# Two groups' weighted sums side by side in an attention and feed-forward kernel on one core

## The chip, the cores and the metric

The kernel runs on one core of a Trainium2 chip. Its time is device microseconds, from one launch that computes the whole batch. The kernel before takes 3255.9 us (median of 3 runs, 3255.81 to 3256.03).

## The reference

32 elements of 512 tokens with 256 features, float32, go through two layers. The first normalises, then does attention with 16 heads of 16 features, an output projection, a residual and layer norm, a feed-forward block of 1024 (lin1, exact gelu, lin2) and another layer norm. The softmax runs over the axis of the *queries*:

```python
scores = jnp.einsum('bthd,bshd->bhts', q, k) * softmax_scale
attention = jax.nn.softmax(scores, axis=-2)
post = jnp.einsum('bhts,bshd->bthd', attention, v)
post = jax.nn.gelu(post, approximate=False) / math.sqrt(S)
```

So each key has its own maximum and its own sum of exps, and the sum can be put onto the rows of `v`. The second layer normalises again, computes a router's logits over 8 experts, takes the softmax and the two best, and multiplies one feed-forward block (`w1`, tanh gelu, `w2`), which all experts share, by the sum of the two weights made to add to one. Both layers add their input.

## The kernel before

Every engine has an instruction stream of its own, written out by hand; semaphores tie them together. A turn of the outer loop (`body(i)`) works on several elements at once: the projections Q, K, V of element i+1, the attention of element i (`cur`), the second half of the feed-forward block (lin2) of element i-1 (`prv`), and router and expert block of element i-2 (`old`). Turns 3 to 29 run in a hardware loop; those before and after are written out with the parts that exist. Element 0's turn has no lin2 and no router part, the last element's (31) has no projections.

A turn has two stages. In the **score stage** an element's 64 tiles of scores (a head and 128 keys by 512 queries) are made in 16 groups of 4. For tile t: TensorE makes the scores in one of four PSUM banks (`scores`, L513); VectorE finds the negated maximum (`find_max`, L973); ScalarE writes the exp to one of 12 slots of `E` and the row's sum to `Z` (`exp`, L793). `scores(t)` waits for exp t-4, which frees the bank. When a group's four exps are done, GpSimd (`scale_v`, L1281 and L1288) takes the power -1 of the sums and writes the scaled rows of `v` to `vpad`, of which there are two in turn, so it waits for the weighted sum of group gr-2. Then TensorE adds the group's **weighted sum** (`add_pv`, L529): four matmuls into four strips of 32 partitions of the bank `pv`, which use the array as four tiles of 128x32 (128\*32 in the rows); in float32 each is two passes, so a group is 8 recorded matmuls. Exp t of a group waits for the sum of the group three before it (`E` has 12 slots). The last group's rows are scaled by VectorE (`scale_last`), and its sum is added in the next stage.

Between the scores TensorE gets other work, at places that a table `PLACES` gives as (group, place): place 0 lies behind the group's first score, 1 behind the third, 2 behind the fourth; a group's line holds the scores of the group after it (`scores(4 * gr + 4 + j)`). The work comes in pieces: F (lin2, 16 pieces of 6 matmuls, the last two with 2 bias matmuls more), Q (projection of queries and keys, 8 pieces), V (4), N (transposes for the router and expert block, 2) and R (the router's logits, 16 matmuls of 16 columns). Two F and two Q pieces go ahead of the groups (`FIRST`). The streams of ScalarE and VectorE follow the same table through `place_behind`, which puts the copies, low parts and the reduction of the logits a few tiles later. Weights and activations are split into a high and a low part, so most products are three matmuls; GpSimd makes the parts for lin2 (`lin2_split`, L1260 and L1262), two `hs` slots in turn, before the groups that `SPLIT_AT` names. Each split waits for the piece of lin2 that frees its slot.

In the **second stage** TensorE runs the expert block (`ffn1`, `ffn2`), the output projection, and lin1.

Of the kernel before, what the change touches and what calls it, by code (L numbers as in the profile page):

```python
# [18 lines left out]
def reached(eng, sem, count):  # L19

    if not (isinstance(count, int) and count <= 0):
        eng.wait_ge(sem, count)


def build(nc, x, wqk, wv, wo, w1, w2, f1, f2, wr, bqk, bl1, bf1, rows, shift, gb, ln1c, ident_in, masks_in, out):
# [6 lines left out]
    CH = S // P  # L32
    HALF = H // 2
    G = 16
# [5 lines left out]
    with ctx:  # L40
# [3 lines left out]
        def sem(name):  # L44
            return ctx.enter_context(nc.semaphore(name))
# [142 lines left out]
        s_ntlo = sem("nT_lo")  # L188
        s_rt = sem("router_logits")
# [77 lines left out]
        def carrier(eng):  # L267
# [9 lines left out]


        PLACES = {(gr, at): w for gr, at, *w in (
# [5 lines left out]
        SPLIT_AT = (0, 2, 4, 6, 9, 11)  # L285
        FIRST = (("F", 0), ("F", 1), ("Q", 0), ("Q", 1))

        def place_behind(t, lag):
# [6 lines left out]
        def head_of(gr, j):  # L295

            half, par, sc = gr // 8, gr % 8 // 4, gr % 4
            return half, sc, par, half * HALF + 2 * j + par

        def stages(i):  # L300

            if not isinstance(i, int):
                return True, True, True, True
            return i + 1 < B, 0 <= i < B, 1 <= i <= B, i >= 2
# [127 lines left out]
        def _(pe):  # L434
# [59 lines left out]
            def body(i):  # L494
                nxt, cur, prv, old = stages(i)
                m, o = i - 1, i - 2
# [19 lines left out]
                def add_pv(gr):  # L516
                    half, sc, par, _ = head_of(gr, 0)
                    if gr < G - 1:
                        pe.wait_ge(s_vpad, (G - 1) * i + gr + 1)
                    else:  # L520
                        pe.wait_ge(s_vlast, i + 1)
                    if gr == 0:
                        reached(pe, s_l1g, 8 * i)
                        if isinstance(i, int) and i == 0:
                            pe.wait_ge(s_vc, 2)
                    if gr == 8:
                        pe.wait_ge(s_praw, i + 1)
                    for j in range(4):
                        mm = pe.matmul(PV[32 * j:32 * j + 32, :], vpad[:, gr % 2, par, j, :], E[:, (4 * gr + j) % ES, :],  # L529
                                       start=(gr % 8 == 0), stop=(gr % 8 == 7))  # L530
                    mm.then_inc(s_pv, 1)

                def project(n):
                    job, kt = n // 2, n % 2
                    if n == 0:
                        pe.wait_ge(s_atlo, 2 * (i + 2))
                        if cur:
                            reached(pe, s_l1g, 8 * m + 7)
                            if isinstance(i, int) and i == 0:
                                pe.wait_ge(s_vc, 2)  # L540
                    elif kt == 0 and cur:
                        pe.wait_ge(s_qklo, 4 * (i + 1) + job)
                    mm = feature_major(qk_bank(i, job)[:], xT, Wqk, (0, 2, 1, 3)[job], (kt,))
                    if kt == KT - 1:
                        mm.then_inc(s_qk, 1)
# [30 lines left out]
                        pe.wait_ge(s_rc, 10 * (o - 1) + 1)  # L576
                    transposes(QL, xr[:, 2 * pr:2 * pr + 2, :]).then_inc(s_nt, 1)

                def router():
                    pe.wait_ge(s_ntlo, 2 * (o + 1))  # L580
                    for n in range(CH):
                        dst = QL[:, 2 * n * NE:2 * (n + 1) * NE].rearrange("p (r e) -> p r e", r=2)
                        for kt in range(KT):
                            for a in range(2):

                                mm = pe.matmul(dst, nT[:, a, kt, n * P:(n + 1) * P], Wr[:, :, kt, :],  # L586
                                               start=(kt == 0 and a == 0), stop=(kt == 1 and a == 1))
                    mm.then_inc(s_rt, 1)

                def other(kind, n):  # L590
                    if kind == "Q" and nxt:
                        project(n)
                    if kind == "V" and nxt:
                        project_v(n)
                    if kind == "F" and prv:
                        lin2(n)
                    if kind == "N" and old:
                        n_transposes(n)
                    if kind == "R" and old:
                        router()  # L600

                if isinstance(i, int) and i == 1:
                    pe.wait_ge(s_llo, NL)
# [3 lines left out]
                for kind, n in FIRST:  # L607
                    other(kind, n)
                for gr in range(G):
                    for j in range(4):  # L610
                        if cur and gr + 1 < G:
                            scores(4 * gr + 4 + j)
                        if j == 1 and cur and gr >= 1:
                            add_pv(gr - 1)
                        at = (0, None, 1, 2)[j]
                        if (gr, at) in PLACES:
                            other(*PLACES[gr, at])
# [72 lines left out]
                if old:  # L690
                    ffn1(0)
                    ffn1(1)
                if cur:
                    add_pv(G - 1)
                if old:
                    for k in range(2, FT):
# [18 lines left out]
                for k in range(FT):  # L715
                    if cur:
                        lin1(k)
                    if has_after(i) and k in (4, 6):
                        n = k // 2 - 2
# [169 lines left out]
        def _(dve):  # L889
# [66 lines left out]
            def body(i):  # L956
                nxt, cur, prv, old = stages(i)
                m, o = i - 1, i - 2
# [12 lines left out]
                def find_max(t):  # L971
                    dve.wait_ge(s_score, T * i + t + 1)
                    dve.tensor_reduce(negmax[:, t:t + 1], SB[t % 4][:], AX.X, ALU.max, negate=True).then_inc(s_max, 1)  # L973
# [51 lines left out]
                for t in range(T + 8):  # L1025
                    if cur and 0 <= t < T:
                        find_max(t)
                    if t == 6 and nxt:
                        qk_lo(0)
                    for kind, n in place_behind(t, 3):  # L1030
                        if kind == "Q" and n % 2 == 1 and nxt:
                            qk_lo(n // 2)
                        if kind == "N" and old:
                            n_lo(n)
                        if kind == "R" and old:
                            router_logits()
                if cur:
                    scale_last()
# [146 lines left out]
        def _(pool):  # L1185
# [60 lines left out]
            def body(i):  # L1246
# [73 lines left out]
                for gr in range(G):  # L1320
                    if prv and gr in SPLIT_AT:
                        lin2_split(2 + SPLIT_AT.index(gr))
                    if old and gr in (5, 7):
# [88 lines left out]
```

## Time and profile before

| | |
|---|---|
| median of 3 runs | 3255.9 us |
| profiled execution, own time | 3253.73 us |
| its span, first to last instruction | 3251.9 us |
| TensorE, matmuls | 3153.7 us busy, 97% |
| VectorE / ScalarE / GpSimd | 2420.2 (74%) / 2284.1 (70%) / 2002.9 us (62%) |
| element 15, from its first score to the next element's | 97.89 us (1514.99 to 1612.88) |

In rows, PE is TensorE, PEld its weight loads, DVE VectorE, ACT ScalarE, POOL GpSimd; L513 is a line of the kernel. A row of a timeline joins neighbouring instructions of one kind (x4) and gives the start of the first and the time to the end of the last. Matmuls are pipelined, so the recorded ends overlap the next starts; differences of starts tell what a matmul takes in a stream. Brackets hold idle time before the row and what ended it.

### The profile page before, as it was taken

The numbers are of one execution on the slowest core, as the hardware profiler recorded it, in microseconds if no ns is written. First come the engines' busy times: TensorE is split into PE (matmuls) and PEld (weight loads), VectorE is DVE, ScalarE is ACT, GpSimd is POOL, SyncE is SP. The second block draws the span as 40 slices with busy tenths as digits, with TensorE's granted clock in tenths as the row PEclk, the third lists the DMA queues.
The fourth block names the chain that finished last, engine by engine and source line by source line (L and its number), as shares of the span: only waits on it lengthen the run. The fifth ranks groups of instructions, "written<-read, shape, count | busy, mean of one in ns | idle before, by whom it ended". The sixth has DMA issues, their size and how long they took to land.

```text
span 3251.9 us, 69824 instructions
## 1 busy us (share of the span) xinstructions
PE 3153.7 (97%) x19616; PEld 2290.7 (70%) x19616; DVE 2420.2 (74%) x4979; ACT 2284.1 (70%) x5442; POOL 2002.9 (62%) x2619
## 2 busy tenths in 40 slices
PE   5889999999999999999999999999999999999998
PEld 3556677776677776677776677776777776777777
DVE  4668777778777778777778777787777787777773
ACT  3667776667776667776678776678776678776773
POOL 4666666656666666666666666666666666666553
PEclk8889999999999999999999999999999999999999
DMA  6333433233422333322333332333332333332210
GB/s 187 76 91 91 105 84 73 80 86 90 103 77 72 80 93 90 103 78 64 84 97 90 95 85 62 86 95 93 91 85 66 83 94 97 88 85 63 75 27 20
DMA packets 171255, 275.20 MB, mean 85 GB/s; under 512 B 13878, under 2 KB 63164, under 8 KB 171196
## 3 DMA queue, kind: packets, MB, share of 16 engines
q1 hardware_dynamic: 171196, 274.48, 32.5%
q8 instruction: 29, 0.48, 0.1%
q14 instruction: 30, 0.25, 0.0%
HBM read 173.76 MB, written 100.66 MB: 84 GB/s over the span
## 4 chain that ended last, share of the span: by engine, by line
PE 87%; issue 2%; DVE 2%; ACT 1%; POOL 0%; DVEq 0%; ACTq 0%; POOLq 0%
PE bl L478 21%; PE score L467 17%; PE score L513 15%; PE pv L529 14%; PE ql L467 8%; PE ql L457 4%; PE pv L467 3%; PE ql L586 2%; PE pv L457 1%; PE ql L449 1%; PE bl L442 1%; DVE negmax L973 1%; PE bl L449 1%; DVE aT L963 1%; ACT aT L756 1%
## 5 line engine op out<-in xcount | busy, mean ns | idle before, releaser
L973 DVE TENSOR_REDUCE negmax<-score 128x1 f32<-128x512 f32 x2048 | 1319.6, 686 | 344.4 <-PE score L513 338.2
L793 ACT ACTIVATE E<-score,negmax 128x512 f32<-128x512 f32 x2048 | 1385.1, 689 | 112.7 <-DVE negmax L973 101.5
L513 PE MATMUL score<-qst,kst 128*128 128x512 f32 x2048 | 781.2, 431 | 19.4 <-ACT E L793 11.1
L1281 POOL TENSOR_TENSOR rZ<-Z,minus_c 128x4 f32<-128x4 f32 x480 | 485.3, 1011 | 502.5 <-ACT E L793 502.3
L513 PEld LDWEIGHTS score<-qst,kst 128*128 128x128 f32 x2048 | 362.7, 189 | 468.4 <-ACT E L793 438.0
L529 PE MATMUL pv<-E,vpad 128*32 128x512 f32 x4096 | 549.7, 609 | 10.8 <-POOL vpad L1288 6.6
L478 PEld LDWEIGHTS bl<-W,hs 128*128 128x128 f32 x3072 | 435.4, 189 | 39.6 <-POOL hs L1262 6.1
L478 PE MATMUL bl<-W,hs 128*128 128x256 f32 x3072 | 450.2, 282 | 5.0 <-POOL hs L1262 5.0
L793 ACT ACTIVATION_READ_ACCUMULATOR E<-score,negmax 128x1 f32 x2048 | 419.1, 205 | 0.0
L467 PE MATMUL score<-xT,F 128*128 128x512 f32 x1536 | 377.1, 401 | 0.0
L467 PEld LDWEIGHTS score<-xT,F 128*128 128x128 f32 x1536 | 285.4, 189 | 115.3 <-issue 50.3
L1262 POOL TENSOR_TENSOR hs<-g,hs 128x512 fp32r<-128x512 f32 x256 | 330.3, 1290 | 21.3
L1260 POOL TENSOR_SCALAR hs<-g 128x512 fp32r<-128x512 f32 x256 | 159.2, 622 | 206.4 <-PE bl L478 163.5
L823 ACT ACTIVATE E<-score,bf_c 128x512 f32<-128x512 f32 x256 | 176.6, 691 | 142.3 <-PE score L467 141.5
L1206 POOL TENSOR_SCALAR veps<-mv 128x2 f32<-128x2 f32 (+1 forms) x224 | 71.0, 317 | 302.5 <-DVE mv L930 289.0
L948 DVE TENSOR_TENSOR xT<-bl,xT 128x512 fp32r<-128x512 f32 x64 | 44.2, 692 | 264.2 <-ACT xT L741 264.2
L467 PE MATMUL ql<-xT,Wqk 128*128 128x512 f32 x744 | 212.9, 401 | 3.9 <-DVE aT L963 0.9
L1213 POOL TENSOR_TENSOR rstd<-veps,half_c 128x2 f32<-128x2 f32 x256 | 204.0, 800 | 10.7
L478 PE MATMUL bl<-F,xT 128*128 128x256 f32 x1536 | 210.1, 282 | 0.0
L467 PE MATMUL score<-aT,W 128*128 128x512 f32 (+1 forms) x960 | 204.5, 354 | 0.0
L478 PEld LDWEIGHTS bl<-F,xT 128*128 128x128 f32 x1536 | 194.6, 188 | 0.0
L478 PE MATMUL bl<-F,hs 128*128 128x256 f32 x1536 | 191.8, 280 | 0.0
(140 smaller groups left out, 4518.7 us busy)
## 6 DMA issues: line engine op xcount, KB each, us to landing
qst<-q_scratch SPq DMA_DIRECT2D x256, 256.0 KB, 6.2
kst<-k_scratch SPq DMA_DIRECT2D x256, 256.0 KB, 4.1
k_scratch<-aT SPq DMA_DIRECT2D x192, 256.0 KB
q_scratch<-aT SPq DMA_DIRECT2D x128, 256.0 KB
xin<-in_x SPq DMA_DIRECT2D x32, 512.0 KB, 3.5
xr<-in_x SPq DMA_DIRECT2D x32, 512.0 KB, 3.5
out<-x SPq DMA_DIRECT2D x64, 256.0 KB, 2.2
g<-in_f SPq DMA_DIRECT2D x4, 512.0 KB, 7.0
```

The source lines that it names most:

```text
L457: mm = pe.matmul(dst, src[:, a, kt, c * P:(c + 1) * P], w[:, b, kt, :], start=(n == 0), stop=(n == 3 * KT - 1))
L467: mm = pe.matmul(dst, w[:, b, kt, m * P:(m + 1) * P], src[:, a, kt, at], start=(kt == 0 and (a, b) == HL[0]), stop=(kt == KT - 1 and (a, b ...
L478: mm = pe.matmul(dst, slot(k, a)[:, at], w[:, b, k, :], start=(k == 0 and c == 0 and (a, b) == HL[0]), stop=False, skip_group_check=True)
L513: pe.matmul(SB[j][:], kst[:, par, j, sc * P:(sc + 1) * P], qst[:, 4 * half + j, :], start=True, stop=True).then_inc(s_score, 1)
L529: mm = pe.matmul(PV[32 * j:32 * j + 32, :], vpad[:, gr % 2, par, j, :], E[:, (4 * gr + j) % ES, :], start=(gr % 8 == 0), stop=(gr % 8 == 7))
L793: act.activation(E[:, t % ES, :], SB[t % 4][:], ACT.Exp, bias=negmax[:, t:t + 1], accum_out=Z[:, t // 4, t % 4:t % 4 + 1]).then_inc(s_exp, 1)
L823: act.activation(tile2(k), SB[k % 4][:], ACT.Gelu_apprx_tanh, bias=bf1_c[:, k:k + 1]).then_inc(s_n1g, 1)
L973: dve.tensor_reduce(negmax[:, t:t + 1], SB[t % 4][:], AX.X, ALU.max, negate=True).then_inc(s_max, 1)
L1213: pool.tensor_tensor(rstd[:, n, c:c + 2], veps[:, n, c:c + 2], half_c[:], ALU.pow).then_inc(s_rs[n], 1)
L1260: pool.tensor_scalar(hs[:, k % 2, 0, :], g[:, k, :], 1.0, 0.0, ALU.mult, ALU.add).then_inc(s_f2hi, 1)
L1262: pool.tensor_tensor(hs[:, k % 2, 1, :], g[:, k, :], hs[:, k % 2, 0, :].bitcast(F32), ALU.subtract).then_inc(s_f2lo, 1)
L1281: pool.tensor_tensor(rZ[:, gr % 2, :], Z[:, gr, :], minus_c[:], ALU.pow).then_inc(s_rz, 1)
```

## The change

The weighted sums of two groups are added one behind the other, at every even group from 2 on; groups 14 and 15 are added together in the second stage, behind the second tile of `ffn1`. The router's logits are made in two halves, at two places, and their reduction on VectorE follows the second. The pieces of lin2 are put at other places, mostly at place 2, and one of the splits moves from group 6 to group 7. N 1 moves from place 1 to place 0 of group 12.

```diff
         PLACES = {(gr, at): w for gr, at, *w in (
-            (0, 0, "F", 2), (0, 1, "F", 3), (1, 0, "Q", 2), (1, 1, "Q", 3), (2, 0, "F", 4), (2, 1, "F", 5),
-            (3, 0, "Q", 4), (3, 1, "Q", 5), (4, 0, "F", 6), (4, 1, "F", 7), (5, 0, "Q", 6), (5, 1, "Q", 7),
-            (6, 0, "F", 8), (7, 0, "V", 0), (7, 1, "V", 1), (8, 0, "F", 9), (8, 1, "F", 10), (9, 0, "V", 2),
-            (9, 1, "V", 3), (10, 0, "F", 11), (11, 0, "N", 0), (11, 1, "F", 12), (12, 0, "F", 13), (12, 1, "N", 1),
-            (13, 0, "F", 14), (14, 0, "R", 0), (14, 1, "F", 15))}
-        SPLIT_AT = (0, 2, 4, 6, 9, 11)
+            (0, 0, "F", 2), (0, 1, "F", 3), (1, 0, "Q", 2), (1, 1, "Q", 3), (0, 2, "F", 4), (3, 0, "Q", 4),
+            (3, 1, "Q", 5), (2, 2, "F", 5), (4, 2, "F", 6), (5, 0, "Q", 6), (5, 1, "Q", 7), (6, 2, "F", 7),
+            (7, 0, "V", 0), (7, 1, "V", 1), (7, 2, "F", 8), (8, 2, "F", 9), (9, 0, "V", 2), (9, 1, "V", 3),
+            (9, 2, "F", 10), (10, 2, "F", 11), (11, 0, "N", 0), (11, 1, "F", 12), (11, 2, "F", 13), (12, 0, "N", 1),
+            (13, 0, "F", 14), (13, 2, "R", 0), (14, 0, "R", 1), (14, 2, "F", 15))}
+        SPLIT_AT = (0, 2, 4, 7, 9, 11)
...
-                def router():
-                    pe.wait_ge(s_ntlo, 2 * (o + 1))
-                    for n in range(CH):
+                def router(part):
+                    if part == 0:
+                        pe.wait_ge(s_ntlo, 2 * (o + 1))
+                    for n in range(2 * part, 2 * part + 2):
...
-                    mm.then_inc(s_rt, 1)
+                    if part == 1:
+                        mm.then_inc(s_rt, 1)
...
-                        if j == 1 and cur and gr >= 1:
+                        if j == 1 and cur and gr >= 2 and gr % 2 == 0:
+                            add_pv(gr - 2)
                             add_pv(gr - 1)
...
                 if cur:
+                    add_pv(G - 2)
                     add_pv(G - 1)
...
-                        if kind == "R" and old:
+                        if kind == "R" and n == 1 and old:
                             router_logits()
```

## Rows read from the trace of the kernel before

**Rows 1.** The page: busy us (share) xinstructions by engine; the chain of waits by engine.

```profile
PE 3153.7 (97%) x19616; PEld 2290.7 (70%) x19616; DVE 2420.2 (74%) x4979; ACT 2284.1 (70%) x5442; POOL 2002.9 (62%) x2619
...
PE 87%; issue 2%; DVE 2%; ACT 1%; POOL 0%; DVEq 0%; ACTq 0%; POOLq 0%
```

**Rows 2.** Windows: the score stage of element 15; columns as in the first line.

```profile
core 0: us, PE busy (x) PEld busy (x) DVE busy (x) ACT busy (x) POOL busy (x), PEclk, DMA share, GB/s
1514.99:1571.17 56.18, 55.67 (x349) 35.37 (x347) 45.56 (x76) 50.18 (x136) 35.90 (x48) 1.00 0.38 103
```

**Rows 3.** TensorE's timeline, element 15's start: start us, us, engine, line, operation, tiles.

```profile
1514.99 1.09 PE L513 MATMUL score<-qst,kst 128*128 128x512 f32 x4
1515.92 1.59 PE L478 MATMUL bl<-W,hs 128*128 128x256 f32 x12
1517.35 1.56 PE L467 MATMUL ql<-xT,Wqk 128*128 128x512 f32 x6
...
1520.88 0.39 PE L513 MATMUL score<-qst,kst 128*128 128x512 f32 x1
1521.54 0.49 PE L513 MATMUL score<-qst,kst 128*128 128x512 f32 x1 [0.26 <-ACT E L793]
1522.14 0.98 PE L467 MATMUL ql<-xT,Wqk 128*128 128x512 f32 x3
```

**Rows 4.** TensorE's timeline around one weighted sum.

```profile
1522.96 0.40 PE L513 MATMUL score<-qst,kst 128*128 128x512 f32 x1
1523.28 1.06 PE L529 MATMUL pv<-E,vpad 128*32 128x512 f32 x8
1524.28 0.49 PE L513 MATMUL score<-qst,kst 128*128 128x512 f32 x1
1524.61 0.86 PE L467 MATMUL ql<-xT,Wqk 128*128 128x512 f32 x3
1525.31 0.62 PE L513 MATMUL score<-qst,kst 128*128 128x512 f32 x2
```

**Rows 5.** Timeline inside that sum: its weight loads; its second pass alone.

```profile
1523.28 0.16 PEld L529 LDWEIGHTS pv<-E,vpad 128*32 128x32 f32 x8 [0.37 <-issue]
...
1523.73 0.61 PE L529 MATMUL pv<-E,vpad 128*32 128x512 f32 x4
```

**Rows 6.** TensorE's timeline, scores 28 to 30 and what follows.

```profile
1541.93 1.38 PE L513 MATMUL score<-qst,kst 128*128 128x512 f32 x3
1543.15 0.87 PE L457 MATMUL ql<-Wv,xT 128*128 128x256 f32 x6
```

**Rows 7.** Timelines of TensorE, VectorE, ScalarE: one score, its maximum, its exp (element 31).

```profile
3096.11 0.50 PE L513 MATMUL score<-qst,kst 128*128 128x512 f32 x1
...
3096.65 0.69 DVE L973 TENSOR_REDUCE negmax<-score 128x1 f32<-128x512 f32 x1 [0.74 <-PE score L513]
...
3097.38 0.69 ACT L793 ACTIVATE E<-score,negmax 128x512 f32<-128x512 f32 x1 [0.34 <-DVE negmax L973]
```

**Rows 8.** ScalarE's timeline: exps 4 and 5 of element 15.

```profile
1520.69 0.70 ACT L793 ACTIVATE E<-score,negmax 128x512 f32<-128x512 f32 x1
...
1521.35 0.71 ACT L793 ACTIVATE E<-score,negmax 128x512 f32<-128x512 f32 x1
```

**Rows 9.** GpSimd's timeline: a lin2 split, a power, a copy.

```profile
1524.93 0.62 POOL L1260 TENSOR_SCALAR hs<-g 128x512 fp32r<-128x512 f32 x1
1525.63 1.29 POOL L1262 TENSOR_TENSOR hs<-g,hs 128x512 fp32r<-128x512 f32 x1
1527.61 1.01 POOL L1281 TENSOR_TENSOR rZ<-Z,minus_c 128x4 f32<-128x4 f32 x1 [0.69 <-ACT E L793]
...
1536.21 0.62 POOL L1275 TENSOR_SCALAR x<-z 128x512 f32<-128x512 f32 x1
```

**Rows 10.** Waits in element 0's stage (56 to 113 us): us in total, times, longest.

```profile
PE pv L529 <- POOL vpad L1288: 5.4, 4, 2.2
```

**Rows 11.** TensorE's timeline in element 31: scores behind a sum, two groups apart.

```profile
3092.87 1.37 PE L513 MATMUL score<-qst,kst 128*128 128x512 f32 x3
...
3098.95 1.37 PE L513 MATMUL score<-qst,kst 128*128 128x512 f32 x3
```

More of the change, by code:

```diff
@@ L599, in other @@
                     if kind == "R" and old:
-                        router()
+                        router(n)
                 if isinstance(i, int) and i == 1:
```

## The prediction

> **What bounds the kernel now.** I read the page first: TensorE is busy for 97% of the span and the chain that ended last runs through it for 87% [rows 1]. So only time taken off TensorE, or idle time put onto it, can count. Next, where in an element: the 64 scores of element 15 lie in a stage of 56.18 us, in which TensorE shows 55.67 us busy at full granted clock (1.00, the 2.4 GHz level), ScalarE 50.18 and VectorE 45.56 [rows 2]. The rest of the element, up to the next one's first score, is the two feed-forward blocks; 30 of the 32 elements are alike. Then the timeline of TensorE, to see what "busy" hides. The reader is to look at the starts, because a recorded matmul is longer than its place in the stream: four scores take 0.93 us from start to start (0.23 each), two lin2 pieces 1.43 (0.71 each) [rows 3], a Q piece 0.70 [rows 4].
>
> A weighted sum stands out. The score before it starts at 1522.96, the sum at 1523.28, the next score at 1524.28, what follows that at 1524.61 [rows 4]: 0.32, 1.00 and 0.33, in sum 1.65. Two scores in a dense stream would be 0.46, so a lone group costs 1.19. Its streaming is less: the second of its two passes starts 0.45 after the first (1523.28, 1523.73) [rows 5], so two passes are 0.90 at most. The remaining 0.3 us is the way in and out of the four narrow tiles: a wait before (0.09), a tail after the last pass (0.1), and a score whose weight load lies bare (0.10).
>
> **The change, part by part.**
>
> *Two sums in one go.* No matmul goes; eight of sixteen ways in and out go, per element. In a pair the second group brings its two passes alone. The first group's pass of 0.45 holds a bare load of its own, so I take 0.44 per pass: a pair costs 1.19 + 0.88 = 2.07 against 2.38, a saving of 0.31; eight pairs give **2.48 us per element**. Bounds: at best 0.43 a pass, a saving of 0.33; at worst nothing is saved (2.38). I take the upper region because all eight weight loads of a group, those of its second pass among them, are issued within 0.16 us of its start, while the first pass is still streaming [rows 5]; a third pass's loads should hide in the same way behind the second. Seven pairs lie in the score stage, the eighth is groups 14 and 15 behind the second router-expert tile; there group 14 leaves the stage's end and adds to what follows it, one way in and out less in the sum.
>
> The Trainium skill has a rule against this: "TensorE: Matmul & The Clock Gate", Part 3 (What overlaps and what doesn't) says that weight loads overlap running matmuls only where the row group differs, and these four tiles all use the full 128 rows. By it the second group would pay its load and the tail again. The row of eight loads in 0.16 us speaks against it here.
>
> *What the pair does to the exps.* For 2 us no score is issued, and four score banks are all the lead there is. The loop: an exp's start to the score it frees takes 0.85 (1520.69 to 1521.54) [rows 3, 8]; that score, late and with a bare load, to the pair's start 0.43; the pair to the next score 1.00 + 0.88 = 1.88; that score to its exp 1.27 (3096.11 to 3097.38, the maximum between them) [rows 7]; then three more exps at 0.66 (1520.69 to 1521.35) [rows 8], and the loop closes. In sum **6.41 us for two groups**, whatever TensorE has to do.
>
> TensorE's own work for two groups after the change: 8 scores 1.86, a pair 2.07, and what the table puts there. Groups 2-3 and 4-5 have one lin2 piece and two Q pieces: 0.71 + 1.40, in sum 6.04. So TensorE idles about 0.4 each time: at score 13, 21 and, carried over, at 29; 1.2 us. Groups 6 to 11 have four or more pieces (6.8) and no idle. In groups 12-13 score 59 waits for exp 55: 1.27 + 0.66 + 0.85 = 2.78 after the score behind the pair, and TensorE has 2.2 us to fill that (five scores, the first bare, and a lin2 piece with its bias rows, 8 matmuls instead of 6, 0.94). That idles 0.6, with its bare load 0.65. New idle: **1.85 us**.
>
> *Spread lin2 pieces.* The same 14 pieces. F 4 moves to the place between score 7 and score 8. Score 8 waits now: it starts 0.66 after score 7 instead of 0.23 [rows 3]; the piece fills that 0.43. Of the next wait (0.60 between score 8 and Q 2, for VectorE's low part of the first projection) some 0.15 goes. The three scores that take 1.22 instead of 0.70 + 0.10 [rows 6] lose their wait too, as by then the loop no longer binds. Idle that goes: **1.0 us**. The splits on GpSimd that feed the pieces are two instructions, 0.62 + 1.29 [rows 9]. Each still starts behind the piece that frees its slot and is done before its next piece: F 4 needs the split that begins after F 1, some 3 us earlier. The one moved (group 6 to 7) now stands before the sum of group 7, with a copy of 0.62 and then the power of 1.01: by my count the scaled values land some 0.2 us before the second half of that pair wants them. Its cover is thin; if gone it costs a few tenths in one pair.
>
> *The reciprocals and rings.* Group 2g's scaled values now wait for an earlier sum that runs a group later; but the same scaling waits for its own exps anyway, which end later. Exp 4g+4 reuses the E slots of group g-2: that sum ends 1.06 [rows 4] behind the pair's start, about when ScalarE gets to this exp; I count nothing, at most 0.1 in two places.
>
> *The router in halves.* The same 16 matmuls, half before score 60, half after. No VectorE or DMA work is added; the logits' reduction stays at its place. The score between the halves is let out earlier, which the next pair hides. I count 0, between -0.2 and +0.2. SP's queue issues nothing else and is not moved; the loads of Q and K follow score counts that come earlier only with the whole stage.
>
> *Sum.* Per element 2.48 - 1.85 + 1.0 = **1.63 us**, times 30 = 48.9. Element 0 has no lin2 and waits for GpSimd's weight splits (5.4 us of sums waiting for scaled values) [rows 10]; there I count 0, within 2 us. Element 31 has no projections: its two groups take 6.08 now (3092.87 to 3098.95) [rows 11] and would take the loop's 6.41; six times 0.33, less the last pair's 0.31: it loses 1.7. Total 47.2 off the profiled execution, 3253.73 us (span 3251.9, the rest around it): 3206.5. The median of the runs is 2.2 above that execution: **3208 us**, 1.5% faster.
>
> **Rivals.**
>
> 1. The second group pays load and tail again, 1.00 instead of 0.88: pair 2.19. Loop and work both grow by 0.12, eight times: 1.63 - 0.96 = 0.67 per element, 20 us less the last element's 3: **3238 us**. For: a semaphore wait stands between the groups. Against: the loads of rows 5.
>
> 2. Slower. The exps starve at every pair: the scores stop for 2 us and each of seven pairs costs TensorE 0.65, as I find it for groups 12-13 alone. That is 4.55 idle against 1.0 gone: 3.55, over the 2.48 saved, so 1.07 lost per element, some 32 us, **3290 us**. It decides from an idle of 0.5 us per pair on ((2.48 + 1.0) / 7). For: TensorE and the loop are within 0.4 us of each other in the early groups. Against: groups 6 to 11 have more work than the loop.
>
> 3. No new idle: the late banks are filled in time, as ScalarE is busy for only 50 of 56 us. Then 2.48 + 1.0 = 3.48 per element, 104 us: **3150 us**.
>
> **How the numbers follow.** Forecast 0.72, its own range 3190 to 3225 (idle between 1.3 and 2.4 us per element); rival 1 0.10; rival 2 0.08; rival 3 0.10. The range that should hold the time 8 times in 10 takes part of rivals 1 and 3: 3170 to 3235. A change below 0.2% (6.5 us) cannot be told from none. Faster takes the forecast and rivals 1 and 3, less a little for an unseen cost: 0.89; same 0.04; slower, rival 2 mostly, 0.07.
>
> **What would show it.** In the changed trace a pair should start at 0, with second, third and fourth passes near 0.45, 0.89 and 1.33, and the next score at 1.88; 2.0 means rival 1. The period of an element should be near 96.2 us instead of 97.89, with the score stage short by about 1.3. TensorE should wait for exps at scores 13, 21, 29 and 59, and ScalarE for the first maximum behind each pair; waits at all seven pairs are rival 2, at none rival 3. Score 8 should follow F 4 without a wait. The prediction is wrong if the pair's passes are not dense, or if sums wait for GpSimd's scaled values in the middle elements.

## The result, and the profile after

The changed kernel takes 3199.49 us (median of 4 runs, 3198.70 to 3200.58) against 3255.86 (4 runs): a ratio of 0.983, 95% interval 0.981 to 0.985. The forecast was 3208 us, 1.5% faster.

The page first (busy us and shares; the chain by engine), against [rows 1]:

```profile
PE 3091.7 (97%) x19616; PEld 2320.6 (73%) x19616; DVE 2377.8 (74%) x4979; ACT 2285.0 (71%) x5442; POOL 2005.7 (63%) x2619
...
PE 79%; ACT 6%; issue 5%; DVE 2%; POOL 0%; ACTq 0%; DVEq 0%; POOLq 0%
```

The same 19616 matmuls are busy for 62 us less, and the chain has moved a little from TensorE (87% to 79%) to ScalarE (1% to 6%) and issue (2% to 5%): TensorE now waits more. Element 15 by stages (windows; columns as in the first line, the score stage up to the first matmul of the expert block, then the rest):

```profile
core 0: us, PE busy (x) PEld busy (x) DVE busy (x) ACT busy (x) POOL busy (x), PEclk, DMA share, GB/s
1484.83:1539.25 54.42, 53.66 (x350) 36.31 (x348) 45.18 (x77) 50.55 (x137) 36.28 (x48) 1.00 0.40 106
1539.25:1580.65 41.40, 41.40 (x266) 35.42 (x265) 28.91 (x80) 20.70 (x34) 25.31 (x34) 1.00 0.25 63
```

The first stage takes 54.42 us; before, with the lone sum of group 14 at its end, it took 57.18 (1514.99 to 1572.17). The rest takes 41.40 instead of 40.71, as that sum now lies there. An element (median of elements 2 to 29 without the half-clock stretches described below, from first score to first score) goes from 97.83 to 95.83 us, 2.00 less; foreseen were 1.63.

Now the pairs (timeline of TensorE in element 15, from the pair of groups 0 and 1 to that of groups 2 and 3), against [rows 4]:

```profile
1493.90 0.64 PE L513 MATMUL score<-qst,kst 128*128 128x512 f32 x2
1494.73 0.50 PE L513 MATMUL score<-qst,kst 128*128 128x512 f32 x1 [0.19 <-ACT E L798]
1495.16 1.92 PE L529 MATMUL pv<-E,vpad 128*32 128x512 f32 x16
1497.02 0.72 PE L513 MATMUL score<-qst,kst 128*128 128x512 f32 x2
1497.58 0.88 PE L478 MATMUL bl<-W,hs 128*128 128x256 f32 x6
...
1500.39 0.63 PE L513 MATMUL score<-qst,kst 128*128 128x512 f32 x2
1501.22 0.50 PE L513 MATMUL score<-qst,kst 128*128 128x512 f32 x1 [0.20 <-ACT E L798]
1501.65 1.92 PE L529 MATMUL pv<-E,vpad 128*32 128x512 f32 x16
```

A pair is one row of 16 matmuls; from it to the next score are 1.86 us (foreseen 1.88), and from pair to pair 6.49 (foreseen 6.41). Two waits show: scores 13 and 21 each start 0.83 us after the row of two scores before them instead of 0.47, and what stands in the bracket is ScalarE's exp. Between 300 and 3050 us TensorE's only waits in the profile are those of scores for exps, 24.5 us in all; no sum waits for GpSimd's scaled values. Inside the first pair (TensorE's weight loads, and its last pass alone):

```profile
1495.16 0.16 PEld L529 LDWEIGHTS pv<-E,vpad 128*32 128x32 f32 x8 [0.25 <-issue]
1495.62 0.13 PEld L529 LDWEIGHTS pv<-E,vpad 128*32 128x32 f32 x4 [0.30 <-issue]
1496.05 0.13 PEld L529 LDWEIGHTS pv<-E,vpad 128*32 128x32 f32 x4 [0.30 <-issue]
```

```profile
1496.47 0.61 PE L529 MATMUL pv<-E,vpad 128*32 128x512 f32 x4
```

The passes start at 0, 0.46, 0.89 and 1.31 us. The loads of the third pass are made as the second begins (1495.62), those of the fourth as the third begins. So the rule of the Trainium skill that the prediction weighed ("TensorE: Matmul & The Clock Gate", Part 3) does not hold between these four tiles: by it the next score would come at 2.0 us. With scores on both sides that do not wait, as at groups 6 and 7, a pair costs 0.32 + 1.86 + 0.34 less the one score in it, 0.23, and less the one after, 0.23: 2.06 us against 2 x 1.19.

The end of the score stage brings what was not foreseen. Element 20's end, in windows: 3.5 us with the router's halves, and the 3.41 us behind them:

```profile
2012.00:2015.50 3.50, 3.34 (x24) 2.50 (x27) 2.87 (x6) 3.03 (x10) 1.69 (x3) 1.00 0.00 0
2015.57:2018.98 3.41, 3.41 (x18) 1.01 (x11) 1.00 (x7) 1.45 (x4) 2.68 (x4) 0.50 0.00 0
```

The granted clock is 0.50 there, the 1.2 GHz level, though TensorE counts as busy all the time. The pair that begins just before it takes 3.14 us to the next score (2015.08 to 2018.22) instead of 1.86. Such a stretch makes an element 1.64 us longer (97.47 against 95.83). Elements 2 to 29 have 5 of them now and had 2 before, all behind the router's matmuls.

### The profile page after: what moved, and what is told of

Its sections match the earlier page's. It is cut to its first block, busy times and chain, and to the rows that moved or that the text cites. A ratio compares the mean times of both kernels' runs of the same rounds, so it can differ in the third digit from the quotient of the medians.

```text
span 3198.1 us, 69824 instructions
## 1 busy us (share of the span) xinstructions
PE 3091.7 (97%) x19616; PEld 2320.6 (73%) x19616; DVE 2377.8 (74%) x4979; ACT 2285.0 (71%) x5442; POOL 2005.7 (63%) x2619
## 4 chain that ended last, share of the span: by engine, by line
PE 79%; ACT 6%; issue 5%; DVE 2%; POOL 0%; ACTq 0%; DVEq 0%; POOLq 0%
PE bl L478 18%; PE score L467 17%; PE pv L529 14%; PE score L513 12%; ACT E L798 6%; PE ql L467 5%; PE ql L457 4%; PE pv L467 3%; PE ql L587 2%; DVE negmax L978 2%; PE pv L457 1%; PE ql L449 1%; PE bl L449 1%; PE bl L442 1%; ACT aT L761 1%
## 5 line engine op out<-in xcount | busy, mean ns | idle before, releaser
L978 DVE TENSOR_REDUCE negmax<-score 128x1 f32<-128x512 f32 x2048 | 1294.0, 683 | 286.9 <-PE score L513 283.3
L513 PE MATMUL score<-qst,kst 128*128 128x512 f32 x2048 | 744.9, 423 | 35.7 <-ACT E L798 32.1
L529 PE MATMUL pv<-E,vpad 128*32 128x512 f32 x4096 | 502.9, 608 | 5.5 <-DVE vpad L987 2.9
L529 PEld LDWEIGHTS pv<-E,vpad 128*32 128x32 f32 x4096 | 107.2, 110 | 237.4 <-issue 198.8
L1211 POOL TENSOR_SCALAR veps<-mv 128x2 f32<-128x2 f32 (+1 forms) x224 | 78.9, 352 | 305.6 <-DVE mv L935 297.3
L1218 POOL TENSOR_TENSOR rstd<-veps,half_c 128x2 f32<-128x2 f32 x256 | 192.0, 754 | 10.7
```

The lines of the kernel that those rows point to most:

```text
L513: pe.matmul(SB[j][:], kst[:, par, j, sc * P:(sc + 1) * P], qst[:, 4 * half + j, :], start=True, stop=True).then_inc(s_score, 1)
L1218: pool.tensor_tensor(rstd[:, n, c:c + 2], veps[:, n, c:c + 2], half_c[:], ALU.pow).then_inc(s_rs[n], 1)
```

## The experiments

In all of them the number to read is the element without a half-clock stretch (median of elements 2 to 29, from the profiled execution) beside the number of stretches of 3.41 us in these 28 elements. In the run of pairs alone ten stretches are of double length, 6.83 us, and count twice. The time is the median of the runs; the ratios below are to the kernel before as measured beside each run (3252.2 to 3254.3 us), with 95% intervals.

| kernel | sums | lin2's places | router | element, us | stretches | time, us |
|---|---|---|---|---|---|---|
| before | lone | old | whole | 97.83 | 2 | 3255.9 |
| changed | pairs | new | halves | 95.83 | 5 | 3199.5 |
| pairs alone | pairs | old | whole | 98.37 | 31 | 3327.2 |
| places alone | lone | new | halves | 97.76 | 0 | 3248.0 |
| router whole | pairs | new | whole | 96.20 | 12 | 3227.3 |
| score between | split pairs | new | halves | 97.75 | 0 | 3249.3 |
| pairs, router in halves | pairs | old | halves | 97.48 | 15 | 3269.7 |
| work ahead of score 17 | pairs | new | halves | 97.26 | 11 | 3260.6 |
| work behind score 17 | pairs | new | halves | 96.27 | 11 | 3226.1 |
| router apart | pairs | new | halves | 95.48 | 0 | 3183.2 |
| full-width work in the wait | pairs | new | halves | 96.12 | 0 | 3201.1 |
| thin router | pairs | new | a quarter | 94.93 | 0 | 3160.3 |
| half pieces | pairs | cut | halves | 94.88 | 0 | 3165.5 |

**Pairs alone.** In the kernel before:

```diff
-                        if j == 1 and cur and gr >= 1:
+                        if j == 1 and cur and gr >= 2 and gr % 2 == 0:
+                            add_pv(gr - 2)
                             add_pv(gr - 1)
...
                 if cur:
+                    add_pv(G - 2)
                     add_pv(G - 1)
```

> The kernel before with the weighted sums of two groups in one go, and nothing else: places of the pieces, splits and the whole router as before. Theory (a pair saves one way in and out of the narrow tiles, 0.31 us, eight times an element; the exps' loop of 6.4 to 6.5 us for two groups gives some back): groups 2 to 5 have two lin2 pieces each and no idle, groups 6-7 and 10 to 13 have less work than the loop and idle 0.4 to 0.7, score 8 still waits; so 2.48 less about 1.1 to 1.3, 1.2 to 1.4 us per element, 3212 to 3220 us. Rival (the new places of the lin2 pieces make the gain, pairs starve the exps): no gain, 3250 to 3270 us.

Measured: 3327.2 us, 1.023 times before (1.021 to 1.025). Neither theory: the pairs alone make the kernel slower by more than the rival had it. TensorE's timeline in element 15, from score 49 on:

```profile
1581.36 0.48 PE L513 MATMUL score<-qst,kst 128*128 128x512 f32 x1
1582.30 0.50 PE L513 MATMUL score<-qst,kst 128*128 128x512 f32 x1 [0.46 <-ACT E L795]
1582.64 0.87 PE L478 MATMUL bl<-W,hs 128*128 128x256 f32 x6
1583.35 0.40 PE L513 MATMUL score<-qst,kst 128*128 128x512 f32 x1
1584.13 0.50 PE L513 MATMUL score<-qst,kst 128*128 128x512 f32 x1 [0.38 <-ACT E L795]
...
1589.52 1.29 PE L513 MATMUL score<-qst,kst 128*128 128x512 f32 x3
1591.38 0.50 PE L513 MATMUL score<-qst,kst 128*128 128x512 f32 x1 [0.57 <-ACT E L795]
1591.72 2.60 PE L586 MATMUL ql<-Wr,xT 128*128 128x16 f32 x16
1594.17 0.77 PE L513 MATMUL score<-qst,kst 128*128 128x512 f32 x1
1594.88 3.64 PE L529 MATMUL pv<-E,vpad 128*32 128x512 f32 x16
1598.45 0.80 PE L513 MATMUL score<-qst,kst 128*128 128x512 f32 x1
```

Two things are to be seen. Scores 50, 52 and 60 wait 0.46, 0.38 and 0.57 us for exps: the old places leave too little work in front of them. And the router's 16 matmuls take 2.45 us (1591.72 to 1594.17) and the pair behind it 3.57 (1594.88 to 1598.45) instead of 1.70 and 1.86, as in the elements without a stretch: half the clock. The 31 stretches, 29 more than before at 1.64 us each, are 48 us; the starved element, 0.54 us longer than before, makes 15 in 28. That is 63 of the 69 us between the two profiled executions (spans 3320.6 and 3251.9).

**Places alone.** In the changed kernel:

```diff
-                        if j == 1 and cur and gr >= 2 and gr % 2 == 0:
-                            add_pv(gr - 2)
+                        if j == 1 and cur and gr >= 1:
                             add_pv(gr - 1)
...
                 if cur:
-                    add_pv(G - 2)
                     add_pv(G - 1)
```

> The changed kernel with every weighted sum alone at its group, as before; lin2's new places and the router's halves stay. Theory (pairs make the gain, places only remove idle time): between 0 and 1.0 us per element for the waits at score 8 and at scores 28 to 30, 3226 to 3256 us, most likely 3235. Rival (places make the gain): within 15 us of the changed kernel, below 3215 us.

Measured: 3248.0 us, 0.998 (0.997 to 0.999), an element of 97.76. As the theory had it, near the slow end of its range: places and halves without the pairs are worth next to nothing, 0.07 us an element, and the pairs, put on top of them, make 1.93 of the 2.00.

**Router whole.** In the changed kernel:

```diff
-            (13, 0, "F", 14), (13, 2, "R", 0), (14, 0, "R", 1), (14, 2, "F", 15))}
+            (13, 0, "F", 14), (14, 0, "R", 1), (14, 2, "F", 15))}
...
-                    for n in range(2 * part, 2 * part + 2):
+                    for n in range(CH):
```

> The changed kernel with the router's 16 matmuls in one go at the second place, between scores 60 and 61. Theory (the halves are worth nothing in work): within 0.1% of the changed kernel's 3199.5 us; score 60 comes 0.8 us earlier, score 59's wait stays. Rival (in the changed trace the granted clock fell to 0.5 for 3.4 us right behind the halves in 6 elements, before in 2, each costing 1.6 us, because the halves stretch the time in which TensorE has only narrow matmuls and waits): 0 to 3 such stretches and 5 to 8 us faster, 3192 to 3195 us.

Measured: 3227.3 us, 0.992 (0.990 to 0.994). Both fail: the halves are worth 28 us. With nothing between scores 59 and 60, score 60 waits for its exp as score 59 does (0.67 us from the score before it, each), so score 61 and the pair behind it come 0.44 later; the element is 0.37 longer, and there are 12 stretches instead of 5. The halves don't call the stretches forth, they lessen them.

**A score between the two sums.** In the changed kernel:

```diff
-                        if j == 1 and cur and gr >= 2 and gr % 2 == 0:
-
-                            add_pv(gr - 2)
-                            add_pv(gr - 1)
+                        if j in (1, 2) and cur and gr >= 2 and gr % 2 == 0:
+                            add_pv(gr - 3 + j)
```

> The changed kernel with one score (the third of the line) between the two sums of a pair; all else stays, also the later time of the first sum. Theory (what saves is that the narrow tiles follow each other): seven ways in and out come back, 2.2 us per element, and most of the 1.2 us of idle time at scores 13, 21 and 29 goes, as a score is let out earlier; about 0.9 to 1.3 us per element slower than the changed kernel, 3226 to 3240 us. Rival (the later place of the sums and of the pieces saves): 3199 us, or less as the exps starve less.

Measured: 3249.3 us, 0.999 (0.998 to 1.000), an element of 97.75: 1.92 us more than the changed kernel's, where 0.9 to 1.3 were expected. One score between the sums takes back nearly the whole gain: 0.32 us in each of the seven pairs of the stage, of which 0.35 comes back at score 59, where the wait goes. So it is the narrow tiles side by side that save. The waits at scores 13, 21 and 29 were to go, as a score is let out earlier, and they stay, a first sign against the loop that the prediction held responsible:

```profile
1515.72 0.63 PE L513 MATMUL score<-qst,kst 128*128 128x512 f32 x2
1516.54 0.50 PE L513 MATMUL score<-qst,kst 128*128 128x512 f32 x1 [0.19 <-ACT E L796]
1516.97 1.07 PE L529 MATMUL pv<-E,vpad 128*32 128x512 f32 x8
1517.96 0.49 PE L513 MATMUL score<-qst,kst 128*128 128x512 f32 x1
1518.39 1.07 PE L529 MATMUL pv<-E,vpad 128*32 128x512 f32 x8
1519.38 0.50 PE L513 MATMUL score<-qst,kst 128*128 128x512 f32 x1
```

Each sum is back at 0.99 us, with 0.43 from the score before it; behind the second the next score follows after 0.34.

**Pairs, old places, router in halves.** The kernel of pairs alone with these places, and the routine in halves as in the change:

```diff
-            (13, 0, "F", 14), (14, 0, "R", 0), (14, 1, "F", 15))}
+            (13, 0, "F", 14), (13, 2, "R", 0), (14, 0, "R", 1), (14, 1, "F", 15))}
```

> The kernel before with pairs (as in the run of pairs alone) and the router in halves at the changed kernel's places; lin2's places and the splits as before. In the run of pairs alone an element without a half-clock stretch takes 98.35 us against 97.83 before, and 33 units of 3.4 us at half clock lie in 29 elements. Theory (the whole router ahead of a pair lets the clock fall; the old places starve the exps): the halves bring the stretches down to 0 to 10 and 0.4 us per element, so the clock part (50 us) goes and the starvation part stays: an element at 97.8 to 98.2, 3250 to 3270 us. Rival (the clock falls because the old places starve TensorE): the stretches stay at 25 or more, 3310 us or more.

Measured: 3269.7 us, 1.005 (1.004 to 1.007). The time is the theory's, its parts are not: an element of 97.48 (better than expected) and 15 stretches (more). Against pairs alone the halves give 0.89 us per element; against the changed kernel the old places cost 1.65. So with pairs the places are worth 1.65 us an element, and places and halves together 2.54; without pairs the two together are worth 0.07.

**Work ahead of score 17, and behind it.** The prediction put the waits at scores 13, 21 and 29 down to a loop of exps through the pair. Two runs add the same three matmuls (0.70 us) twice an element, on either side of scores 17 and 25. The first, in the changed kernel:

```diff
                     if kind == "Q" and nxt:
+                        if cur and n in (4, 6):
+                            pe.wait_ge(s_qklo, 4 * (i + 1) + n // 2)
+                            for k, (a, b) in enumerate(HL):
+                                pe.matmul(QL[:], Wqk[:, b, 0, 0:P], xT[:, a, 0, :], start=(k == 0), stop=(k == 2))
                         project(n)
```

> The changed kernel with three matmuls more ahead of Q 4 and of Q 6 (a projection's first part, done into the same bank and overwritten by the piece itself): 0.70 us more for TensorE in groups 2-3 and in groups 4-5 of 31 elements. Theory (there the exps' loop of 6.49 us sets the pace and TensorE idles 0.36 us plus a bare weight load of 0.10 at scores 21 and 29): the idle time takes up 0.4 to 0.46 of each, so 0.25 to 0.3 us each, 0.5 to 0.6 us per element, 15 to 19 us slower than the changed kernel, 3215 to 3219 us. Rival (TensorE's own work sets the pace, the waits are by the way): 1.4 us per element, 43 us, 3243 us.

Measured: 3260.6 us, 1.002 (1.001 to 1.003), an element of 97.26: 1.43 more, the rival's number. (The element is from the profiled execution, with 11 stretches; that took 3251.6 us, and the median of the ten lies 9 us above it at a granted clock lower by some 0.004, so the element is the sounder figure.) The loop of the theory is refuted as what sets score 21. The second:

```diff
+                    if cur and n in (5, 7):
+                        m0 = (0, 2, 1, 3)[job] * P
+                        for a, b in HL:
+                            pe.matmul(QL[:], Wqk[:, b, 1, m0:m0 + P], xT[:, a, 1, :], start=False, stop=False)
                     mm = feature_major(qk_bank(i, job)[:], xT, Wqk, (0, 2, 1, 3)[job], (kt,))
```

> The changed kernel with three matmuls more ahead of Q 5 and of Q 7 (the second part of two projections is counted twice there, so the output differs): 0.70 us more for TensorE between scores 17 and 21, and between 25 and 29. The run with the same work ahead of Q 4 and Q 6, so before scores 17 and 25, paid all of it (score 21 came 0.72 us later, score 29 1.42). Theory (score 21 waits for the exp of score 17, and a score takes 1.98 us from its start to the score that its exp lets out, 1.15 to the exp and 0.83 on; TensorE has 1.63 us of work in between): here the wait of 0.36 us and the bare load of 0.10 take up part, 0.25 us each is left, 0.5 us per element: an element at 96.3 us, 3215 us. Rival (TensorE's work sets the pace): 1.4 us per element as there, 97.2 us, 3243 us.

Measured: 3226.1 us, 0.992 (0.990 to 0.994), an element of 96.27: 0.44 more. The two, side by side (TensorE's timeline up to the pair of groups 2 and 3):

```profile
1527.42 0.86 PE L467 MATMUL ql<-xT,Wqk 128*128 128x512 f32 x3
1528.12 0.63 PE L513 MATMUL score<-qst,kst 128*128 128x512 f32 x2
1528.59 0.86 PE L467 MATMUL ql<-xT,Wqk 128*128 128x512 f32 x3
1529.29 0.63 PE L513 MATMUL score<-qst,kst 128*128 128x512 f32 x2
1530.11 0.50 PE L513 MATMUL score<-qst,kst 128*128 128x512 f32 x1 [0.19 <-ACT E L802]
```

```profile
1510.34 0.62 PE L467 MATMUL ql<-xT,Wqk 128*128 128x512 f32 x2
1510.80 0.63 PE L513 MATMUL score<-qst,kst 128*128 128x512 f32 x2
1511.27 0.85 PE L546 MATMUL ql<-xT,Wqk 128*128 128x512 f32 x3
1511.97 0.86 PE L467 MATMUL ql<-xT,Wqk 128*128 128x512 f32 x3
1512.66 0.86 PE L513 MATMUL score<-qst,kst 128*128 128x512 f32 x3
```

In the first, scores 17 and 18 start at 1528.12 and score 21 waits as before, at 1530.11, 1.99 us later. In the second, scores 19, 20 and 21 stand in one row, without a wait. So score 21 waits for what score 17 has to go through, maximum and exp, some 2 us from score to score, and only work between the two fills it. (Both profiled executions also have 11 stretches instead of 5, 10 us of each time.)

The changed kernel's own trace agrees (ScalarE's exps 16 and 17 of element 15; VectorE's maxima from that of score 17 on):

```profile
1499.62 0.68 ACT L798 ACTIVATE E<-score,negmax 128x512 f32<-128x512 f32 x1
1500.39 0.69 ACT L798 ACTIVATE E<-score,negmax 128x512 f32<-128x512 f32 x1
...
1499.66 1.89 DVE L978 TENSOR_REDUCE negmax<-score 128x1 f32<-128x512 f32 x3 [0.22 <-PE score L513]
```

Exp 17 begins 0.77 us after exp 16, where the two before follow at 0.68 and 0.66: its maximum, for which VectorE stood idle until score 17, came last. But for that it could have begun some 0.1 us earlier, so the loop of exps lies close beneath.

**The router apart.** In the changed kernel:

```diff
-            (13, 0, "F", 14), (13, 2, "R", 0), (14, 0, "R", 1), (14, 2, "F", 15))}
+            (13, 0, "R", 0), (13, 1, "F", 14), (14, 0, "R", 1), (14, 2, "F", 15))}
```

> The changed kernel with the router's first half before lin2 piece 14, and that piece between scores 58 and 59, so that full-width work lies between the halves and in the wait at score 59. Theory (score 59 waits 0.44 us for its exp; the granted clock falls where narrow matmuls and that wait come together): the wait goes, 0.4 us per element, 12 us, and the half-clock stretches in the middle elements go from 5 to 0 or 1, 7 us: 3180 us. Rival (the clock falls for the pairs, whatever stands before): 4 to 6 stretches remain, 3187 us; if the wait comes back elsewhere as well, 3199 us.

Measured: 3183.2 us, 0.978 (0.977 to 0.980), an element of 95.48 and no stretch: as the theory had it. Two things move here at once, the wait at score 59 and the place of the narrow matmuls; the next two runs take them one at a time.

**Full-width work in the wait, and a thin router.** The first, in the changed kernel:

```diff
+                def wide():
+                    pe.wait_ge(s_ntlo, 2 * (o + 1))
+                    for k in range(6):
+                        pe.matmul(QL[:, D:2 * D], Wqk[:, 0, 0, 0:P], nT[:, 0, 0, 0:D], start=(k == 0), stop=(k == 5))
...
+                    if kind == "X" and old and cur:
+                        wide()
...
-            (13, 0, "F", 14), (13, 2, "R", 0), (14, 0, "R", 1), (14, 2, "F", 15))}
+            (13, 0, "F", 14), (13, 1, "X", 0), (13, 2, "R", 0), (14, 0, "R", 1), (14, 2, "F", 15))}
```

> The changed kernel with six full-width matmuls of 256 columns (into columns that nobody reads) between scores 58 and 59, where TensorE waits 0.44 us; the router's halves stay where they are. Theory A (the clock falls because that wait and the narrow router matmuls come together): the half-clock stretches of the middle elements go from 5 to 0 or 1. Theory B (the router's matmuls alone, 16 with two or three scores between them, let it fall, whatever lies before): 4 to 10 stretches stay. Under both the element without such a stretch takes 0.15 to 0.3 us more than 95.83, for 0.70 us of work in a wait of 0.44 and a bare load: 3200 us under A, 3207 us or more under B.

Measured: 3201.1 us, 0.984 (0.983 to 0.986); an element of 96.12, 0.29 more, and no stretch: theory A. TensorE's timeline from score 57 to score 61:

```profile
1531.74 0.85 PE L513 MATMUL score<-qst,kst 128*128 128x512 f32 x2
1532.42 0.87 PE L595 MATMUL ql<-xT,Wqk 128*128 128x256 f32 x6
1533.13 0.40 PE L513 MATMUL score<-qst,kst 128*128 128x512 f32 x1
1533.36 0.95 PE L587 MATMUL ql<-Wr,xT 128*128 128x16 f32 x8
1534.17 0.48 PE L513 MATMUL score<-qst,kst 128*128 128x512 f32 x1
1534.49 0.95 PE L587 MATMUL ql<-Wr,xT 128*128 128x16 f32 x8
1535.30 0.47 PE L513 MATMUL score<-qst,kst 128*128 128x512 f32 x1
```

The router's halves are as near to each other as before, only the wait ahead of them is filled. The second:

```diff
-                        for kt in range(KT):
-                            for a in range(2):
-                                mm = pe.matmul(dst, nT[:, a, kt, n * P:(n + 1) * P], Wr[:, :, kt, :],
-                                               start=(kt == 0 and a == 0), stop=(kt == 1 and a == 1))
+                        mm = pe.matmul(dst, nT[:, 0, 0, n * P:(n + 1) * P], Wr[:, :, 0, :], start=True, stop=True)
```

> The changed kernel with 4 of the router's 16 matmuls (one for each 128 tokens; the others are left out, so the router's weights differ). Score 59 waits as before. Theory A (the wait together with the narrow matmuls): 0 or 1 half-clock stretches in the middle elements, since the narrow ones are nearly gone. Rival C (the wait and the pair behind it let the clock fall, the router has no part): 4 or more stretches. The element gains up to 12 times 0.10 us, less what the pair's scores then wait: 94.7 to 95.3 us, 3160 to 3185 us.

Measured: 3160.3 us, 0.972 (0.970 to 0.973); an element of 94.93 and no stretch, though score 59 waits as before (0.67 us from score 58, in both). So with the router in halves neither the wait (with a quarter of the narrow matmuls) nor the narrow matmuls without the wait are enough: it takes both, one behind the other. The executions that were not profiled agree: their mean granted clock is 0.986 to 0.987 in the changed kernel and 0.989 to 0.991 in these two. Whether the pair behind has a part is not shown, as no run has the halves and the wait without it. The two kernels with lone sums and halves fit in: score 59 starts 0.32 to 0.34 us after score 58 there, without the wait, and they have no stretch. With the router whole the clock can fall without that wait and without a pair, as in the kernel before (0.34, and 2 stretches).

**Half pieces.** The kernel of the router apart, with a kind H (three of a piece's six matmuls) and

```diff
...
+            (0, 0, "F", 2), (0, 1, "F", 3), (0, 2, "F", 4), (1, 0, "Q", 2), (1, 1, "Q", 3), (1, 2, "H", 10),
+            (2, 2, "H", 11), (3, 0, "Q", 4), (3, 1, "Q", 5), (3, 2, "F", 6), (4, 2, "F", 7), (5, 0, "Q", 6),
+            (5, 1, "Q", 7), (5, 2, "H", 16), (6, 2, "H", 17), (7, 0, "V", 0), (7, 1, "V", 1), (7, 2, "F", 9),
+            (8, 2, "F", 10), (9, 0, "V", 2), (9, 1, "V", 3), (9, 2, "H", 22), (10, 2, "H", 23), (11, 0, "N", 0),
...
+                    if kind == "H" and prv:
+                        lin2(n // 2, (n % 2,))
```

> The kernel of the router apart, and in it lin2's pieces 5, 8 and 11 cut into halves of three matmuls, with pieces 5 to 11 moved ahead so that groups 0 to 5 have half a piece (0.36 us) more and groups 6 to 11 less. Theory (waits of 0.36 us at scores 13, 21 and 29 are room that the loop leaves, and groups 6 to 11 are 0.27 to 0.43 us above the loop): the halves fill the waits, and groups 6 to 11 come down to the loop: 0.8 to 0.9 us per element under the run with the router apart, 25 us, 3155 us. Rival (the loop's length depends on the work, so filling it lengthens it): no gain over the router apart, 3180 us.

Measured: 3165.5 us, 0.973 (0.971 to 0.974); an element of 94.88, 0.60 less than with the router apart (0.8 to 0.9 expected), no stretch. Half a piece lies behind score 11, a whole one behind score 19 and half a piece behind score 27, so between scores 9 and 13, 17 and 21, 25 and 29, on the right side, and the waits are gone: scores 13, 21 and 29 start 0.23 to 0.25 us after the score before them. It is the fastest of the kernels that leave nothing of the reference out, 1.1% under the changed one.

## Why the prediction was right, and where it was not

- **The pair's price** (2.07, a saving of 0.31) was right: 2.06. That the gain hangs on this is shown by lone sums at the new places, which lack 1.93 of the 2.00 us, and by the score between the sums, which takes back 1.92. The sign named for it, passes at 0, 0.45, 0.89 and 1.33, is what the trace has (0, 0.46, 0.89, 1.31).
- **New idle time** (1.85 us) was right in size and place: 0.36 and a bare load of 0.10 at each of scores 13, 21 and 29, 0.44 + 0.10 at score 59, in sum 1.92. For score 59 the mechanism was right too (2.77 us from the score behind the pair, foreseen 2.78). It **was wrong** for scores 13, 21 and 29: "In sum **6.41 us for two groups**, whatever TensorE has to do". TensorE does have a part: from pair to pair 6.49 us are its 1.86 for the pair, 2.21 from the score behind it to score 17 with the work put there, 1.99 from score 17 to score 21 through maximum and exp, and 0.43 to the next pair. Work ahead of score 17 is paid in full, so no loop through the pair holds score 21; the way from score 17 does. That 6.41 came so near was luck, as the loop lies some 0.1 us beneath. Where TensorE has little else to do, in element 31, the loop is what the trace shows, 6.38 us from pair to pair:

```profile
3029.97 1.92 PE L529 MATMUL pv<-E,vpad 128*32 128x512 f32 x16
...
3036.35 1.92 PE L529 MATMUL pv<-E,vpad 128*32 128x512 f32 x16
```

- **Idle time that goes** (1.0 us) was the mis-sized term. 2.00 = 8 x 0.32 less 1.92 plus what goes: 1.36 us. Score 8 follows piece 4 without a wait (0.43), and some 0.4 goes at the three scores of [rows 6], both as foreseen (those three are scores 30 to 32, not 28 to 30 as their title has it). The way from score 8 to score 9 lost 0.28 (1.41 to 1.13) where 0.15 was counted; the rest is spread over small waits that were not counted.
- **The places** were priced for the waits that they fill in the kernel before. What they do is another thing: with the router in halves, pairs at the old places take an element 0.35 us under the kernel before, at the new places 2.00. The prediction worked out the idle time with the new places, so its sum held, but it did not see that neither part is worth much alone.
- **The router in halves** was put at 0; with the pairs it is worth 0.37 us an element, the wait at score 60 that it fills, and the stretches of half clock that it avoids. Those were in no term: 5 instead of 2 cost 5 us.
- **Element 0** was put at 0 and gained 3.5 us; element 1, put at 1.63 like the others, gained 2.8. The half-clock time in these two fell from 47.8 to 34.1 us; it is 34.1 to 37.6 in every other kernel of the table too, with pairs or without, and why stays open. **Element 31** was to lose 1.7 and its part of the span grew by 5.0: score 57 comes 2.5 us later by the exps' pace, and score 63, behind one half-clock stretch, 3.5. The rest lies in what follows the scores, where 14.0 us instead of 9.6 are at half clock; why stays open.
- The rivals: the second group does not pay again (1.86, not 2.0). The slower rival, pairs that starve, is what pairs with the old places show, with the clock on top; in the changed kernel it has no place. The third, no new idle time, is refuted by the 1.92.
- **The sum** is in part luck: 0.37 us more in each element and the first two elements (some 15 us faster than forecast) stand against the stretches and element 31 (some 8 us slower).

## What to carry to other kernels

Where a kernel goes in and out of narrow tiles, count the ways in and out, not the matmuls, and put the narrow groups side by side; then look at the score (or whatever feeds the next engine) right before the long row, and lay other work between it and the one whose result frees its buffer, since only work there fills the wait. A change to one part of such a schedule has no price of its own: here pairs cost 2% or save 2% by where the other pieces lie, the router's among them. And count the stretches of half clock per repeat before comparing two schedules.

## What the runs showed of the hardware

Going into the four narrow tiles of 128x32 and out again costs TensorE 0.32 us here: two lone sums at 1.19 against a pair at 2.06. The Trainium skill ("TensorEngine Tiling (Array Packing)", Tiling Modes, Key Properties) says that a change of the tiling mode drains TensorE. The trace agrees as far as it goes: the score behind a pair starts 0.55 us after the last pass (1496.47 to 1497.02), where passes follow each other at 0.42 to 0.46. Within the mode a further group's weights load while a pass runs (the third pass's at 1495.62, its matmuls from 1496.05).

The granted clock of TensorE fell to 0.50 for 3.41 us among or behind the router's matmuls of 16 columns, while the engine counts as busy (3.34 of 3.50 us before the fall in element 20). It did so 0, 2, 5, 11, 12 or 15 times in 28 elements, by kernel, and for 31 times that long with the pairs alone. Filling a wait of 0.44 us ahead of these matmuls with full-width work brought 5 to 0, and so did leaving out 12 of the 16. Which of the elements were struck changes from kernel to kernel; why these and not others stays open.
